# Expert tiles: eight slots of up and down products, arranged anew, in a fused mixer and mixture-of-experts kernel

**Profiler page.** One profiled execution on the slowest core, in us unless ns is written; L12 is line 12 of the kernel. 1 busy time (PEld: TensorE's weight loads), 2 busy tenths in 40 slices (PEclk: granted clock), 3 DMA queues, 4 the chain that ended last, 5 costly groups with the idle time before them and its releaser, 6 DMA issues.

```text
span 1812.7 us, 49393 instructions
## 1 busy us (share of the span) xinstructions
PE 1571.7 (87%) x18308; PEld 1206.0 (67%) x18308; DVE 1117.4 (62%) x3756; ACT 938.7 (52%) x3010; POOL 852.2 (47%) x1143
## 2 busy tenths in 40 slices
PE   1799899999999999899999999989888887999880
PEld 0466577677677676677667677657766676887770
DVE  5556666567766757757766676644554665776762
ACT  0456555445545555455554555524444565776660
POOL 3446433435634733644653473453232247725646
PEclk9999999999999999999999999958888999999995
DMA  5232999970000000000000000033244467886852
GB/s 127 94 95 78 327 349 348 349 246 9 18 2 4 24 2 2 24 4 2 15 12 2 5 22 2 2 108 111 95 123 130 124 188 233 258 255 203 278 168 68
DMA packets 172926, 204.08 MB, mean 113 GB/s; under 512 B 13216, under 2 KB 155632, under 8 KB 172688
## 3 DMA queue, kind: packets, MB, share of 16 engines
q1 hardware_dynamic: 148368, 115.92, 20.2%
q0 software_dynamic: 20432, 83.99, 14.6%
q10 hardware_dynamic: 3888, 1.00, 0.3%
HBM read 98.21 MB, written 102.66 MB: 111 GB/s over the span
## 4 chain that ended last, share of the span: by engine, by line
PE 60%; DVE 13%; POOL 10%; issue 7%; ACT 5%; DMA 2%; POOLq 0%; SPq 0%; DVEq 0%; ACTq 0%
PE psum L812 12%; PE psum L601 11%; PE psum L733 5%; POOL work L1240 5%; PE psum L688 3%; PE psum L742 2%; DVE work L1289 2%; PE psum L673 2%; DVE work L1450 2%; DVE work L1594 1%; PE psum L902 1%; PE psum L903 1%; PE psum L901 1%; ACT psum L1056 1%; DVE work L1587 1%
## 5 line engine op out<-in xcount | busy, mean ns | idle before, releaser
L1056 ACT ACTIVATE psum<-psum 128x8 f32<-128x8 f32 x1024 | 166.9, 163 | 567.4 <-PE psum L812 556.8
L812 PEld LDWEIGHTS psum<-work,w5T 128*128 128x128 f32 x2048 | 329.8, 199 | 175.6 <-DVE work L1450 144.8
L1450 DVE TENSOR_TENSOR work<-psum,work 128x8 f32<-128x8 f32 x1024 | 175.6, 172 | 436.4 <-ACT psum L1056 421.0
L812 PE MATMUL psum<-work,w5T 128*128 128x8 f32 x2048 | 374.1, 255 | 53.5 <-DVE work L1450 44.3
L601 PE MATMUL psum<-work,identh 128*128 128x512 f16 x1086 | 415.6, 388 | 5.4 <-issue 4.0
L870 PE MATMUL psum<-work 128*128 128x256 f16 x680 | 190.8, 281 | 13.4 <-issue 9.5
L1166 POOL TENSOR_TENSOR work<-work 128x512 f32<-128x512 f32 x128 | 136.7, 1068 | 125.6 <-DVE work L1352 125.4
L1587 DVE SCALAR_TENSOR_TENSOR work<-psum,work 128x256 f32<-128x256 f32 x340 | 152.0, 479 | 67.8 <-PE psum L872 62.7
L871 PE MATMUL psum<-work 128*128 128x256 f16 x680 | 191.4, 281 | 0.0
L872 PE MATMUL psum<-work 128*128 128x256 f16 x680 | 191.3, 281 | 0.0
L601 PEld LDWEIGHTS psum<-work,identh 128*128 128x128 f16 x1086 | 181.4, 167 | 12.0 <-issue 2.6
(11 more groups left out here) (288 smaller groups left out, 3698.2 us busy)
## 6 DMA issues: line engine op xcount, KB each, us to landing
xs<-work SPq DMA_DIRECT2D x2, 13184.0 KB, 60.7
ys<-work SPq DMA_DIRECT2D x2, 13184.0 KB, 77.2
work<-xs SPq DMA_DIRECT2D x85, 128.0 KB
ys<-work SPq DMA_DIRECT2D x85, 128.0 KB
xs<-work SPq DMA_DIRECT2D x1, 9088.0 KB, 70.3
ys<-work SPq DMA_DIRECT2D x1, 9088.0 KB, 71.4
work<-in_W SPq DMA_DIRECT2D x24, 256.0 KB, 2.9
wd<-work SPq DMA_DIRECT2D x48, 128.0 KB, 1.9
```

The source lines that it names most:

```text
L812: e.matmul(U[:, B * s:B * s + B], AT, R[:, :, past:past + 1].rearrange("p b o -> p (b o)"), start=False, stop=True, skip_group_check=True) ...
L1056: e.activation(u, u, ACT.Tanh).then_inc(s_th, 1)
L1450: e.tensor_tensor(R[:, :, s:s + 1].rearrange("p b o -> p (b o)"), U[:, B * s:B * s + B], g[:, :, s:s + 1].rearrange("p b o -> p (b o)"), A ...
```

**Old kernel.**

| | before |
|---|---|
| median of 3 runs | 1810.17 us |
| profiled execution, its own time | 1814.46 us |
| its span in the profile | 1812.7 us |
| mean granted TensorE clock | 0.944 |
| TensorE busy | 1571.7 us (87%) |
| VectorE busy | 1117.4 us (62%) |
| ScalarE busy | 938.7 us (52%) |
| GpSimd busy | 852.2 us (47%) |
| first and last up product of a tile | 1210.7 to 1757.2 us |
| last product of the recurrence | 1417.4 us |

**Task.**

```python
def _L1_attn_ref(x, A, B, W_in, b_in, W_gate, b_gate, W_out, b_out):
    ...
    def step(state, t):
        inp_t, gate_t, u_t = t
        s = jnp.tanh(state @ A.T + u_t)
        s = gate_t * s + (1.0 - gate_t) * inp_t
        return (s, s)
    ...

def _L1_ffn_ref(x, Wr, br, W1, b1, W2, b2, W3, b3):
    E, D, DFF = (8, 128, 512)
    ...
    logits = xt @ Wr + br
    pr, idx = jax.lax.top_k(logits, 2)
    w = jax.nn.softmax(pr, axis=-1)
    ...
    for e in range(W1.shape[0]):
        h = jax.nn.silu(xt @ W1[e] + b1[e]) * (xt @ W2[e] + b2[e])
        y = y + (h @ W3[e] + b3[e]) * cw[:, e:e + 1]
```

**Change tried.** The up products take four slots (0 to 3), two chunks in each, instead of eight slots with one chunk each. The down products take four slots (12 to 15) instead of two (14 and 15): each half of the output in two parts of two chunks, and the first part waits only for the first half of the low parts. The copy of the transposed tokens moves from slot -3 to -5, the four Silu from 2 to 5 to 2, 4, 5 and 6, the two float16 copies from 8 and 10 to 8 and 9, the multiplies from 6 to 9 to 5 to 8, and the subtractions from 10 and 11 to 9 and 10. No product or other operation is added or taken away.

```diff
@@ TensorE @@
-                elif 0 <= k <= 7:
-                    up(i, k // 4, k % 4)
-                elif k in (14, 15):
-                    half_ = k - 14
+                elif 0 <= k <= 3:
+                    up(i, k // 2, 2 * (k % 2))
+                    up(i, k // 2, 2 * (k % 2) + 1)
+                elif 12 <= k <= 15:
+                    half_, part = divmod(k - 12, 2)
                     if half_ == 0:
-                        e.wait_ge(s_hl, 2 * i + 2)
+                        e.wait_ge(s_hl, 2 * i + part + 1)
+                    if k == 12:
                         wait(e, s_ye, i)
                         if i < OWN:
                             e.wait_ge(s_xe, i + 3)
                         elif i == OWN:
                             e.wait_ge(s_sl, NJ)
                     o = bY(i)[:, D * half_:D * half_ + D]
-                    e.matmul(o, oh[:, i:i + 1].broadcast_to([P, P]), m.b3s[:, :], start=True, stop=False)
-                    for ch in range(NC4):
+                    if part == 0:
+                        e.matmul(o, oh[:, i:i + 1].broadcast_to([P, P]), m.b3s[:, :], start=True, stop=False)
+                    for ch in (2 * part, 2 * part + 1):
...
-                    if half_:
+                    if k == 15:
                         last.then_inc(s_dn, 1)
@@ ScalarE @@
-                if k == -3:
+                if k == -5:
                     e.wait_ge(s_xt, i + 1)
                     wait(e, s_b, 2 * (i - 1))
                     e.copy(xT[i % 2], bT).then_inc(s_xe, 1)
-                elif 2 <= k <= 5:
-                    ch, h = k - 2, (k - 2) // 2
+                elif k in (2, 4, 5, 6):
+                    ch = max(k - 3, 0)
+                    h = ch // 2
...
-                elif k in (8, 10):
-                    h = (k - 8) // 2
+                elif k in (8, 9):
+                    h = k - 8
@@ VectorE @@
-                if 6 <= k <= 9:
-                    ch, h = k - 6, (k - 6) // 2
+                if 5 <= k <= 8:
+                    ch, h = k - 5, (k - 5) // 2
...
-                elif k in (10, 11):
-                    h = k - 10
+                elif k in (9, 10):
+                    h = k - 9
```

**Estimate beforehand.** The prediction took TensorE as nearly the bound of the tiles alone, 4.35 of 4.6 us each. From 1810 us it took 13 us for tiles alone and 5 us beside the recurrence: 1792 us, between 1776 and 1807.

**Effect.** Change in run time: -2.4%.

The changed kernel takes 1763.41 us (median of 3 runs, 1763.21 to 1769.2) against 1810.17 us: ratio 0.9755, 95% interval 0.9723 to 0.9788, 46.8 us faster.

What follows compares the result with a forecast made beforehand.

Steps and rivals of the forecast that it cites:

- The bound of the tiles alone and their wait: 64 tiles alone: TensorE needs 4.35 of 4.6 us each, the rest one wait that should go; 13 us gained, at most 16.
- waits at the start of a tile: Tiles alone: stalls for gathers and loads stay and take some of the at most 16 us, leaving 13 us.
- The gain beside the recurrence: Some 21 tiles beside the recurrence: no product removed, shorter copy wait and no slot with a whole down half; 5 us.
- I count 5 us: The forecast's whole gain for the tiles beside the recurrence, after allowing for slots with two up chunks.
- the wait for the copy: Down products waiting for the transposed-token copy, 13.5 us in 19 tiles, should shrink; part of the 5 us beside the recurrence.
- The clock: Low TensorE clock beside the recurrence, named only in the slower case of 1820 us; slower by over 0.2% had chance 0.09.
- Two up chunks in one slot: Beside the recurrence they exceed its latency; in the slower case 0.6 us more per tile in 21 tiles.
- The even spread: Beside the recurrence, no slot carries a whole half of the down products; part of the 5 us, no size of its own.

**Why the prediction was wrong: the direction was right, the gain beside the recurrence was taken as 5 us and was 35.**

**Main cause.** The kernel went from 1810.17 to 1763.41 us, 46.8 us, and most of that comes from the stretch where 21 tiles run beside the recurrence: 206.6 us before, 171.7 us after. The kernel before lost time there in two ways, both in the two slots of eight that hold the down products, which took 2.00 and 1.79 us where a step of the recurrence by itself takes 0.85 us.

- The down products waited for ScalarE's copy of a later tile's transposed tokens, which ran behind a Silu; the recurrence's next product stood behind them in TensorE's queue. Moving the copy alone two slots ahead took the stretch to 185.4 us and the kernel to 1792.8 us. In the changed kernel, the copy put one slot later and behind a Silu again brought the stretch back to 200.1 us and the kernel to 1792.3 us.
- Thirteen down products and three up products in one slot are 13 x 0.0575 + 3 x 0.11 + 0.15 = 1.2 us of TensorE at the full clock, more than 0.85 us. With the copy early, spreading the down products over four slots and keeping the copy's slot free of a Silu took a further 13.3 us off, to 172.1 us.

**The bound of the tiles alone and their wait.** The prediction took TensorE's own work to be 4.35 us a tile, read the rest as the wait of the down products for the last multiply, copy and subtraction, and counted 13 us for its end, at most 16. That step held in kind: the wait fell from 33.4 to 3.0 us and the stretch by 17.3 us, a little more than its most. The four kernels profiled with pairs of up products took 319.2 to 327.7 us alone, the four with single ones 331.1 to 339.9 us, and neither the four down slots nor the new places on ScalarE and VectorE were needed for it. It also held that waits at the start of a tile take part of it: they grew by 13 us. But the wait is no exact price. With copy, four down slots and Silu moved and up products still one chunk a slot, the waits before the down products were 32.3 and 8.7 us, as long as in the kernel before, and the stretch alone took 331.1 us, 8 us less than the 339.3 us without the move of the Silu. These 8 us come from one profile each and their cause stays open.

**The gain beside the recurrence.** "I count 5 us" is the step that failed, and two things went wrong in it. First, the wait for the copy was mis-sized. The 13.5 us in 19 waits that the prediction set against this stretch come from a window that reaches 60 us past it; 8.9 us of them lie among the tiles alone, where moving the copy gained nothing (339.9 and 339.1 us). Beside the recurrence the idle time was 5.8 us in 15 waits. And that view counts from the modelled end of the product before: between starts, the down products came 0.74 us after the recurrence product in the example, where 0.15 us would do, and 0.6 x 20 tiles is 12 us. On average it was 0.70 us, and 0.23 us with the copy early, which makes 9 us. Secondly, the prediction said that no slot would any longer carry a whole half of the down products and gave it no price, though its own distances give 1.2 - 0.85 = 0.35 us a slot, 40 times, 14 us. Both together would have been 26 us and the total 1771 us.

**The clock.** The prediction named the low clock only as a way to be slower. In the kernel before, 179 of 480 distances between down products beside the recurrence were at half clock, and a group of 13 at half clock took 1.23 us in place of 0.67. With the copy early 57 were left, in the changed kernel none. At 0.05 us each, the 179 are 9 us. Behind up products 87 distances were at half clock before and 41 after, another 5 us at 0.11 us each. These 14 us are an upper estimate of the clock's part in the 34.9 us, as a slot with room to spare loses nothing by it. That the clock rose because TensorE no longer waits ahead of the down products is shown only by its going together with the copy, moved early (mean granted clock 0.85 to 0.93) and late (0.96 to 0.90); no kernel here keeps the waits and holds the clock.

**Two up chunks in one slot.** The prediction feared that they exceed the recurrence's latency. Six up products take 0.65 us, and in quiet tiles the recurrence products of such slots start 0.85 us apart, 1.07 us where four transposes join them. Three of the four slots did grow on average (0.96 to 1.15, 0.87 to 0.97 and 1.10 to 1.21 us), and the slots without up products gave it back. The kernel with single up chunks, four down slots and the copy and the Silu moved needs 172.1 us for the stretch, the changed one 171.7.

**The even spread.** The prediction counted on it too. The changed kernel with its down products back in two slots, now free of up products, takes 1764.2 us against 1763.4. What matters here is that no slot's queue on TensorE is much longer than a step of the recurrence, not that the slots are alike.

**What to carry to other kernels.**

Where a latency chain and filler work share an engine that takes its work in order, take the chain's own pace from a quiet slot and list the filler of every slot beside it: what a slot holds above that pace is paid, and a slot with less gives nothing back. Look first at what the first filler product of a long slot waits for, since its wait holds the chain behind it too; here one copy on another engine, two slots earlier, was worth 18 us of the kernel's time. Count a wait from start to start of the instructions, not by the idle time of a pipelined engine alone, and count only the waits inside the stretch that they are to price.

**What the runs showed of the hardware.**

In the kernel before, the granted clock fell again and again where bursts of products follow short waits. The down products that started at 1368.21 us after such a wait ran at half rate from the second distance on (timeline of PE):

```profile
1368.21 0.26 PE L898 MATMUL psum<-b3s,work 128*128 128x128 f16 x1 [0.35 <-ACT work L1077]
1368.27 0.31 PE L901 MATMUL psum<-work 128*128 128x128 f16 x1
1368.38 0.31 PE L902 MATMUL psum<-work 128*128 128x128 f16 x1
1368.49 0.31 PE L903 MATMUL psum<-work 128*128 128x128 f16 x1
```

The first pair is 0.06 us apart, the following ones 0.11 us: the clock went from 2.4 to 1.2 GHz, and the waits ahead of such bursts were below 1 us. One wait does not decide it: the burst at 1360.13 us, behind a wait of the same 0.35 us, ran at the full rate. With the same products and the wait gone, no distance of 440 between down products was at half rate. The Trainium skill, "TensorE: Matmul & The Clock Gate", section "HAM oscillation — how this bites in real kernels", tells of a kernel whose bursts start at the lower clock again and again because each follows a wait. The trace here agrees in direction only, with 0.85 and 0.96 as mean granted clock of the stretch with and without the waits: some bursts behind a wait ran slow and others did not.
